# Ternary feed-forward stage: convolution by diagonal taps on TensorE, a running maximum on VectorE, scaling on GpSimd, batches interleaved

## The chip, the cores and the metric

The kernel is one program on one core of a Trainium2 chip. The metric is the device time of one execution in microseconds (us). The median of three executions of the kernel before is 7034.66 us (7031.77 to 7042.94).

## The reference

The program is a tower of four layers, each an attention and a feed-forward block, over 8 batches of 512 tokens with 256 features. The change touches one block, the feed-forward of the third layer (`L2_ffn`), which is added to the residual stream `h`:

```python
def act_quant(x):
    scale = 127.0 / jnp.clip(jnp.max(jnp.abs(x), axis=-1, keepdims=True), 1e-05)
    return jnp.clip(jnp.round(x * scale), -128, 127) / scale
def weight_quant(w):
    scale = 1.0 / jnp.clip(jnp.mean(jnp.abs(w)), 1e-05)
    return jnp.clip(jnp.round(w * scale), -1, 1) / scale
...
h = bit_linear(x, w1)                                   # 256 -> 1024
h = depthwise_conv1d(h.transpose(0, 2, 1), conv_w, conv_b)   # 3 taps along the tokens
h = h.transpose(0, 2, 1)
h = jax.nn.silu(h)
return bit_linear(h, w2)                                # 1024 -> 256
```

`bit_linear` multiplies the quantised activations (one scale for each token) by ternary weights (one scale for the matrix). `x` is the layer norm of `h`.

## The kernel before

Every block of the tower is a stage that ends in a barrier of all engines. `ternary_ffn` is the stage at hand. Features lie on the 128 partitions in the hidden part (8 tiles `j` of 128 hidden features, each 128 x 512 tokens), tokens lie on the partitions where `h` is read and written (4 tiles `q` of 128 tokens for each batch).

The setup loads four tensors, finds the mean size of both weight matrices and rounds them to -1, 0 and 1. Then a loop runs over the 8 batches, and each engine has its own copy of that loop with semaphores between them. Within a batch the steps are:

- VectorE normalises and quantises the input: `t_x` (L2288), its greatest absolute value for each token `t_amax` (L2290), the scales, and the rounded `t_xq` (L2309).
- The scale of each token must be spread over all partitions, since tokens are then on the free axis. VectorE writes four diagonal tiles `t_diag` (L2301), TensorE multiplies them by a matrix of ones into `t_SP` (L2380), and ScalarE copies that to `t_spread` (L2363 and L2369).
- TensorE transposes `t_xq` into `t_XT` (L2387), ScalarE copies it to `t_xqT` (L2361), and TensorE makes `t_H` (L2394) for one tile `j` after the other.
- For each `j` VectorE multiplies `t_H` by the spread scales into `t_hs` (L2314), and makes the convolution of the three taps in three instructions (L2320, L2322 and L2325) into `t_conv`. ScalarE applies silu with the bias into `t_s` (L2366).
- When all eight `t_s` are there, TensorE transposes them in 32 pieces into `t_TR` (L2402), and VectorE takes the greatest absolute value of each token from those (L2331). The scales are spread as before.
- VectorE multiplies `t_s` by the spread scales (L2341) and rounds to `t_sq` (L2342), eight times each.
- TensorE multiplies `t_sq` by the second weights into `t_O` (L2412). VectorE adds that to `h` (L2349) and takes the moments for the next norm (L114).

VectorE goes through all this for one batch before it starts the next. GpSimd does nothing in this stage.

## Time and profile before

| | |
|---|---|
| median of three executions | 7034.66 us |
| the profiled execution, its own time | 7033.76 us |
| its span in the profile | 7032.0 us |
| granted TensorE clock, mean over the span | 0.896 of full speed |
| busy share of the span: TensorE, VectorE, ScalarE, GpSimd | 83%, 49%, 39%, 8% |

The span is what the profiler sees from the first to the last instruction, and 1.8 us lie around it. The shares are means over stages that differ widely. The granted clock has two levels, 1.2 GHz (0.50) and 2.4 GHz (1.00), and a stretch's mean says how much of it ran at which. Busy time of TensorE is modelled from issue to the end of the pipeline, so consecutive matmuls overlap in it.

### The profile page before, as it was taken

To read this page: it belongs to the slowest core of one execution; us is meant where nothing else is said; L and a number is where in the kernel's file an instruction comes from. 1 tells how busy PE (TensorE), PEld (TensorE's weight loads), DVE (VectorE), ACT (ScalarE), POOL (GpSimd) and SP (SyncE) were. 2 spreads that over 40 slices of the span, in tenths; PEclk is the share of its full clock that TensorE was granted. 3 is DMA by queue.
4 is the path that set the end of the run, shared out by engine and by line. 5 is a ranking of instruction groups with operands and counts; after the bars stand their busy time and mean duration, and the time that the engine had idled before them with its cause. 6 is when DMAs were issued, how large, how long until landed. Compare 5 with 4: busy or idle time off the path is not lost. (4 is left out here: it accounts for less than half of the span.)

```text
span 7032.0 us, 87824 instructions
## 1 busy us (share of the span) xinstructions
PE 5842.4 (83%) x28490; PEld 3574.0 (51%) x28490; DVE 3456.0 (49%) x7185; ACT 2729.3 (39%) x5532; POOL 571.0 (8%) x904
## 2 busy tenths in 40 slices
PE   5999999489969999969999599994999934467766
PEld 3556555356635555535555467773566612244433
DVE  3434544222243453536666322223555577768887
ACT  3444544122234454425666200000455411167750
POOL 2000000101110000001111000000000000024430
PEclk9999999699979999969999699997999955588875
DMA  1000000029710000000000100000000000000000
GB/s 39 1 0 0 0 0 1 19 92 313 279 48 1 0 0 0 0 34 1 0 0 0 34 7 0 0 0 31 1 0 0 0 12 0 0 7 0 0 2 24
DMA packets 91385, 166.05 MB, mean 24 GB/s; under 512 B 30003, under 2 KB 58612, under 8 KB 91124
## 3 DMA queue, kind: packets, MB, share of 16 engines
q1 hardware_dynamic: 84084, 147.53, 6.2%
q0 software_dynamic: 7168, 16.80, 0.9%
q8 instruction: 76, 1.25, 0.1%
q14 instruction: 57, 0.47, 0.0%
HBM read 143.29 MB, written 21.02 MB: 23 GB/s over the span
## 5 line engine op out<-in xcount | busy, mean ns | idle before, releaser
L2693 DVE TENSOR_REDUCE a_negmax<-a_S 128x2 f32<-128x1024 f32 (+3 forms) x512 | 420.9, 822 | 845.8 <-PE a_S L2622 844.1
L2677 ACT ACTIVATE a_prob<-a_S,a_negmax 128x512 f32<-128x512 f32 (+3 forms) x1024 | 531.4, 527 | 134.5 <-DVE a_negmax L2693 132.9
L2620 PE MATMUL a_S<-a_kT,a_qT 72*128 72x512 f32 (+7 forms) x2048 | 544.3, 468 | 41.4 <-ACT a_prob L2677 31.5
L1818 PE MATMUL f1s_D<-f1s_down,f1s_hT 128*128 128x256 f32 x2304 | 501.5, 380 | 15.0 <-DVE f1s_hT L1746 15.0
L1818 PEld LDWEIGHTS f1s_D<-f1s_down,f1s_hT 128*128 128x128 f32 x2304 | 436.4, 190 | 86.8 <-issue 28.1
L949 POOL TENSOR_TENSOR a_weights<-a_weights,triT 128x128 f32<-128x128 f32 x512 | 258.5, 534 | 2542.6 <-DVE a_weights L1116 2542.6
L1006 DVE TENSOR_REDUCE a1f_negmax<-a1f_V 128x1 f32<-128x512 f32 x512 | 329.6, 686 | 229.0 <-PE a1f_V L1391 226.7
L2685 ACT ACTIVATE a_probT<-a_T 128x512 f32<-128x512 f32 x384 | 229.6, 598 | 486.3 <-PE a_T L2653 481.5
L1414 PE MATMUL a_A<-a_q_stacked,a_k_stacked 128*128 128x512 f32 (+3 forms) x1024 | 371.8, 408 | 25.3 <-ACT a_weights L1266 25.1
L2653 PE MATMUL a_T<-ident,a_prob 128*128 128x128 f32 x2560 | 349.9, 276 | 6.2 <-DVE a_prob L2711 5.6
L2620 PEld LDWEIGHTS a_S<-a_kT,a_qT 72*128 72x128 f32 (+1 forms) x2048 | 244.1, 188 | 203.4 <-ACT a_prob L2677 100.0
L1261 ACT ACTIVATE a1f_weights<-a1f_A 128x1024 f32<-128x1024 f32 x256 | 262.0, 1026 | 219.0 <-PE a1f_A L1417 218.3
L1006 DVE TENSOR_REDUCE a_negmax<-a_V 128x1 f32<-128x128 f32 (+3 forms) x512 | 233.4, 487 | 218.2 <-PE a_V L1394 209.3
L2711 DVE TENSOR_SCALAR a_prob<-a_prob,a_recip 128x512 f32<-128x512 f32 (+3 forms) x1024 | 328.9, 385 | 9.1
L2669 PE MATMUL a_O<-a_probT,a_v 128*64 128x512 f32 (+3 forms) x2048 | 303.9, 437 | 7.3 <-ACT a_probT L2685 4.7
L1266 ACT ACTIVATE a_weights<-a_A,a_nthr,a_itau 128x256 f32<-128x256 f32 (+3 forms) x512 | 284.8, 619 | 51.2 <-PE a_A L1414 48.0
L2653 PEld LDWEIGHTS a_T<-ident,a_prob 128*128 128x128 f32 x2560 | 275.4, 141 | 16.4 <-DVE a_prob L2711 6.6
L1765 DVE SCALAR_TENSOR_TENSOR h<-f1s_D,f_weight,h 128x256 f32 (+1 forms) x256 | 112.1, 480 | 334.1 <-PE f1s_D L1818 334.1
L1261 ACT ACTIVATE a_weights<-a_A 128x1024 f32<-128x1024 f32 (+3 forms) x256 | 180.4, 705 | 228.6 <-PE a_A L1419 225.9
L1414 PEld LDWEIGHTS a_A<-a_q_stacked,a_k_stacked 128*128 128x128 f32 x1024 | 195.3, 204 | 135.3 <-issue 64.1
L564 PE MATMUL a_S<-a_xT,a_dw 128*72 128x512 f32 x512 | 230.5, 612 | 0.0
L1414 PE MATMUL a1f_A<-a1f_q_stacked,a1f_k_stacked 128*128 128x512 f32 x512 | 226.6, 443 | 0.0
(471 smaller groups left out, 11006.6 us busy)
## 6 DMA issues: line engine op xcount, KB each, us to landing
moe_wg<-in_L_ffn_routed_gate_w SPq DMA_DIRECT2D x64, 512.0 KB, 5.8
moe_wu<-in_L_ffn_routed_up_w SPq DMA_DIRECT2D x64, 512.0 KB, 6.6
moe_wd<-in_L_ffn_routed_down_w SPq DMA_DIRECT2D x64, 512.0 KB, 5.8
moe_y_rows<-moe_y SPq DMA_DIRECT2D x64, 128.0 KB, 5.4
moe_x_rows<-f0s_xs SPq DMA_DIRECT2D x8, 512.0 KB, 2.9
f_saved<-h SPq DMA_DIRECT2D x1, 4096.0 KB, 13.3
f1s_down<-in_L_ffn_W_experts SPq DMA_DIRECT2D x8, 512.0 KB
r_old<-f_saved SPq DMA_DIRECT2D x8, 512.0 KB, 8.2
```

What stands on the lines that cost most here:

```text
L949: G.tensor_tensor(t, t, c.triT[:, :], ALU.mult).then_inc(masked, 1)
L1006: V.tensor_reduce(negmax[:, g % 2, g, 0, hh * QT + q:hh * QT + q + 1], s[:, 0:keys_of(q)], AX, ALU.max, negate=True).then_inc(v_free, 1)
L1261: X(weights[:, s % ring, 2 * pair:2 * pair + 2, q0:T], bank[:, :, q0:T], ACT.Exp).then_inc(a_free, 1)
L1266: last = X(weights[:, s % ring, hh, q0:T], bank[:, e, q0:T], ACT.Tanh, bias=nthr[:, h:h + 1], scale=itau[:, h:h + 1])
L1414: last = M(o[:, q0:T], stacked["k"][:, h, cols(k)], stacked["q"][:, h // 2, q0:T], start=True, stop=bool(squash))
L1818: last = nc.tensor.matmul(Dn[n_dn % 2][:, r * D:(r + 1) * D], hT[:, j, (q + r) * P:(q + r + 1) * P], down[i][e][:, j, :], start=j == 0, st ...
L2620: nc.tensor.matmul(s[:, e, 0:n], lhs(e, q), rhs(e)[:, 0:n], start=True, stop=False)
L2653: last = nc.tensor.transpose(self.t_bank(j, t)[:, i * P:(i + 1) * P], self.prob[:, j % 2, e, a:a + P], self.c.ident[:, :])
L2669: last = nc.tensor.matmul(self.O[64 * e:64 * (e + 1), k * P:T], v(e, k), self.columns(j, e, k), start=k == 0, stop=k == 2)
L2677: last = nc.scalar.activation(self.prob[:, j % 2, e, self.at[q]:self.at[q] + n], self.bank(b, (j, q))[:, e, 0:n], ACT.Exp, bias=self.negma ...
L2693: self.nc.vector.tensor_reduce(self.negmax[:, j % 2, q, :], self.bank(b, (j, q))[:, :, 0:(q + 1) * P], AX, ALU.max, negate=True).then_inc( ...
L2711: nc.vector.tensor_scalar(p, p, self.recip[:, j % 2, q, e:e + 1], None, ALU.mult).then_inc(self.p_ready, 1)
```

## The change

The function `ternary_ffn` is written anew; the rest of the program is the same. What it does:

- The convolution goes to TensorE. ScalarE makes 24 diagonal tiles `taps` once (one for each `j` and tap, the tap's weights on the diagonal), and `convolve` multiplies each by a shifted view of `hs`, accumulating three f32 products in PSUM tile `C`. Silu reads `C`.
- The transposes of all `s` are gone. ScalarE writes the absolute value of `s` to `size`, VectorE keeps a running maximum of the eight tiles in `peak`, and TensorE transposes only that (four pieces, into `t_SP`), from which VectorE takes each token's greatest value.
- The multiplication of `s` by the spread scales goes to GpSimd. VectorE keeps the rounding.
- The diagonal tiles for the spread scales are made by ScalarE.
- The loops are shifted against each other: while batch `b` goes through `hs`, convolution and silu, batch `b - 1` is scaled, rounded and multiplied by the second weights, and batch `b - 2` is added to `h`. Batches 0 and 1 stand ahead of the loop in VectorE's and TensorE's code, and the last batches' rest behind it. In the last batch GpSimd scales four of the eight tiles and VectorE the other four.
- The halo is cleared by two narrow memsets instead of one of the whole `hs`, and `w2` is rounded after the first batch's input instead of ahead of it.

The core of the diff:

```diff
+        @block.gpsimd
+        def _(pool):
+            G = nc.gpsimd
+
+            def scale_hidden(b, j):
+
+                pool.wait_ge(spread_ready, hidden_spread(b) + 1)
+                G.tensor_tensor(s[:, j, :], s[:, j, :], spread[:, 1, :], ALU.mult).then_inc(scaled, 1)
+
+            with pool.Fori(0, B - 1) as b:
+                for j in range(NH):
+                    scale_hidden(b, j)
+            for j in range(NH // 2):
+                scale_hidden(B - 1, j)
...
+            V.tensor_scalar(flat(cw[:, :, :]), flat(cw[:, :, :]), wmean[:, 0:1], None, ALU.mult).then_inc(cw_ready, 1)
             ch.link(V.reciprocal(winv[:, :], wmean[:, :]))
...
+            def token_scales(b, done):
+
+                lc = Links(done)
+                dve.wait_ge(tr_full, b + 1)
+                lc.link(V.tensor_reduce(amax[:, 1, :], SP_[:, :].rearrange("p (q n) -> p q n", q=QT), AX, ALU.max,
+                                        apply_absolute_value=True))
+                scales(lc.link, 1)
...
+            def raise_peak(b, j):
+
+                dve.wait_ge(size_ready, b * NH + j + 1)
+                if j == 0:
+                    if not is_first(b):
+                        dve.wait_ge(tr_full, b)
+                    V.tensor_copy(peak[:, :], size[:, j, :]).then_inc(peak_step, 1)
+                    return
+                dve.wait_ge(peak_step, b * NH + j)
+                V.tensor_tensor(peak[:, :], peak[:, :], size[:, j, :], ALU.max).then_inc(peak_step, 1)
...
+            def to_hidden(b, j):
+                n = b * NH + j
+                dve.wait_ge(h1_full, n + 1)
+                V.tensor_tensor(hs[:, j, 1:T + 1], H1[j % 2][:, :], spread[:, 0, :], ALU.mult).then_inc(h1_free, 1)
+
+            def quantise_hidden(b, j):
+                if j == 0 and not is_first(b):
+                    dve.wait_ge(o_full, b * 2)
+                dve.wait_ge(scaled, b * NH + j + 1)
+                V.tensor_scalar(sq[:, j, :], s[:, j, :], ROUND, ROUND, ALU.add, ALU.subtract).then_inc(sq_ready, 1)
...
+            def iteration(b):
+
+                done = 0 if is_first(b) else FRONT + 1 + (b - 1) * PER
+                inputs(b, done)
+                if is_first(b):
+                    ternary(1, w2f, w2q)
+                else:
+                    for j in range(EARLY, NH):
+                        raise_peak(b - 1, j)
+                    token_scales(b - 1, done + FRONT + 1)
+                dve.wait_ge(spread_ready, input_spread(b) + 1)
                 for j in range(NH):
-                    n = b * NH + j
-                    dve.wait_ge(S["h1_full"], n + 1)
-                    V.tensor_tensor(hs[:, j, 1:T + 1], H1[j % 2][:, :], spread[:, 0, :], ALU.mult
-                                    ).then_inc(S["h1_free"], 1)
-                    dve.wait_ge(S["h1_free"], n + 3)
-                    dve.wait_ge(S["s_ready"], n + 1)
-                    cv = conv[:, j % 2, :]
-                    steps = n * 2
-                    V.tensor_scalar(cv, hs[:, j, 1:T + 1], cw[:, j, 1:2], None, ALU.mult).then_inc(S["conv_step"], 1)
-                    dve.wait_ge(S["conv_step"], steps + 1)
-                    V.scalar_tensor_tensor(cv, hs[:, j, 0:T], cw[:, j, 0:1], cv, ALU.mult, ALU.add
-                                           ).then_inc(S["conv_step"], 1)
-                    dve.wait_ge(S["conv_step"], steps + 2)
-                    V.scalar_tensor_tensor(cv, hs[:, j, 2:T + 2], cw[:, j, 2:3], cv, ALU.mult, ALU.add
-                                           ).then_inc(S["conv_ready"], 1)
...
+                    to_hidden(b, j)
+                    if not is_first(b) and j > 0:
+                        quantise_hidden(b - 1, j - 1)
+                    if not is_early(b, 2):
+                        if j in (2, 4):
+                            residual(b - 2, j // 2 - 1)
+                        if j in (3, 5):
+                            moments(b - 2, j // 2 - 1)
+                    if j >= NH - EARLY:
+                        raise_peak(b, j - NH + EARLY)
+                if not is_first(b):
+                    quantise_hidden(b - 1, NH - 1)
+                    output_scales().then_inc(step, 1)
...
+            dve.wait_ge(spread_ready, hidden_spread(B - 1) + 1)
+            for i in range(NH // 2):
+                j = NH // 2 + i
+                V.tensor_tensor(s[:, j, :], s[:, j, :], spread[:, 1, :], ALU.mult).then_inc(scaled_here, 1)
+                if i:
+                    quantise_tail(j - 1, scaled_here, i)
+                quantise_tail(i, scaled, (B - 1) * NH + i + 1)
+            quantise_tail(NH - 1, scaled_here, NH // 2)
...
+            def diagonals(i, row, n):
+
+                act.wait_ge(scales_ready, n)
+                for q in range(QT):
+                    last = X(diag[:, i, q, :], c.ident[:, :], ACT.Copy, scale=row[:, q:q + 1])
+                last.then_inc(diag_ready, 1)
...
+            def silu(b, j):
+                n = b * NH + j
+                act.wait_ge(c_full, n + 1)
+                if not is_first(b):
+                    act.wait_ge(sq_ready, n - NH + 1)
+                X(s[:, j, :], C[j % 2][:, :], ACT.Silu, bias=cb[:, j:j + 1]).then_inc(s_ready, 1)
+
+            def sizes(b, j):
+
+                n = b * NH + j
+                act.wait_ge(s_ready, n + 1)
+                if not is_first(b):
+                    act.wait_ge(peak_step, n - NH + 1)
+                X(size[:, j, :], s[:, j, :], ACT.Abs).then_inc(size_ready, 1)
...
+            act.wait_ge(cw_ready, 1)
+            for j in range(NH):
+                for k in range(3):
+                    last = X(taps[:, j, k, :], c.ident[:, :], ACT.Copy, scale=cw[:, j, k:k + 1])
+                last.then_inc(taps_ready, 1)
...
                 for j in range(NH):
-                    act.wait_ge(S["conv_ready"], b * NH + j + 1)
-                    nc.scalar.activation(s[:, j, :], conv[:, j % 2, :], ACT.Silu, bias=cb[:, j:j + 1]
-                                         ).then_inc(S["s_ready"], 1)
-                act.wait_ge(S["sp_full"], b * 2 + 2)
-                nc.scalar.activation(spread[:, 1, :], SP_[:, :], ACT.Copy).then_inc(S["sp_free"], 1)
+                    silu(b, j)
+                    if j > 0:
+                        sizes(b, j - 1)
+                    if j == NH - 2 and not is_last(b):
+                        input_diagonals(b + 1)
+                sizes(b, NH - 1)
...
+            def token_peaks(b):
+                pe.wait_ge(peak_step, (b + 1) * NH)
+                pe.wait_ge(spread_ready, hidden_spread(b))
+                for q in range(QT):
+                    last = nc.tensor.transpose(SP_[:, q * P:(q + 1) * P], peak[:, q * P:(q + 1) * P], c.ident[:, :])
+                last.then_inc(tr_full, 1)
...
+            def iteration(b):
+                pe.wait_ge(xq_ready, b + 2)
...
+                last.then_inc(xt_full, 1)
+                spread_scales(0, input_spread(b))
+                if not is_early(b, 2):
+                    outputs(b - 2, 1)
+                if not is_first(b):
+                    token_peaks(b - 1)
+                pe.wait_ge(xt_free, b + 1)
...
-                    pe.wait_ge(S["h1_free"], b * NH + j + 1)
+                    if j == 2 and not is_first(b):
+                        spread_scales(1, hidden_spread(b - 1))
+                    pe.wait_ge(h1_free, b * NH + j + 1)
                     for k in range(KC):
                         last = M(H1[j % 2][:, :], w1q[:, k, j * P:(j + 1) * P], xqT[:, k, :], start=k == 0, stop=k == KC - 1)
...
+                    last.then_inc(h1_full, 1)
+                    if j >= BEHIND:
+                        convolve(b, j - BEHIND)
+                for j in range(NH - BEHIND, NH):
+                    convolve(b, j)
+                if not is_first(b):
+                    outputs(b - 1, 0)
+
+            def convolve(b, j):
+
+                n = b * NH + j
+                if is_first(b):
+                    pe.wait_ge(taps_ready, j + 1)
+                pe.wait_ge(h1_free, n + 3)
+                if not (isinstance(n, int) and n < 2):
+                    pe.wait_ge(s_ready, n - 1)
+                for k in (1, 0, 2):
+                    last = M(C[j % 2][:, :], taps[:, j, k, :], hs[:, j, k:k + T], start=k == 1, stop=k == 2)
+                last.then_inc(c_full, 1)
```

On VectorE the first place is the run over the hidden tiles and what follows it in a batch (`t_part` is the maximum out of the transposes, `t_amax` what the scales are made from). Before:

```order
L2314 TENSOR_TENSOR t_hs<-t_H,t_spread 128x512
L2320 TENSOR_SCALAR t_conv<-t_hs,t_cw 128x512
L2322 SCALAR_TENSOR_TENSOR t_conv<-t_hs,t_cw,t_conv 128x512
L2325 SCALAR_TENSOR_TENSOR t_conv<-t_hs,t_cw,t_conv 128x512
L2314 TENSOR_TENSOR t_hs<-t_H,t_spread 128x512
...
L2331 TENSOR_REDUCE t_part<-t_TR 128x1
L2334 TENSOR_REDUCE t_amax<-t_part 128x4
...
L2301 TENSOR_SCALAR t_diag<-ident,t_up 128x128 x4
...
L2341 TENSOR_TENSOR t_s<-t_s,t_spread 128x512
L2342 TENSOR_SCALAR t_sq<-t_s 128x512
```

After, in the loop:

```order
L2377 TENSOR_SCALAR t_xq<-t_x 128x1024
...
L2356 TENSOR_TENSOR t_peak<-t_peak,t_size 128x512
L2340 TENSOR_REDUCE t_amax<-t_SP 128x4
...
L2343 TENSOR_SCALAR t_up<-t_up 128x4
...
L2383 TENSOR_TENSOR t_hs<-t_H,t_spread 128x512
L2389 TENSOR_SCALAR t_sq<-t_s 128x512
L2383 TENSOR_TENSOR t_hs<-t_H,t_spread 128x512
L2389 TENSOR_SCALAR t_sq<-t_s 128x512
L2396 SCALAR_TENSOR_TENSOR h<-t_O,t_back,h 128x256
```

The three convolution instructions and the multiplication of `t_s` are gone from between the tiles; the rounding of the batch before and the addition to `h` of the batch before that stand there, and the maxima (`t_peak`) stand behind the next batch's `t_xq`.

On TensorE the second place is one turn of its loop. Before (the row of `t_H` stands eight times, that of `t_TR` eight times):

```order
L2380 MATMUL t_SP<-t_diag,ones 128x128 x4
L2387 MATMUL t_XT<-identb,t_xq 128x128 x8
L2394 MATMUL t_H<-t_xqT,t_w1q 128x512 x2
...
L2402 MATMUL t_TR<-ident,t_s 128x128 x4
...
L2380 MATMUL t_SP<-t_diag,ones 128x128 x4
L2412 MATMUL t_O<-t_w2q,t_sq 128x256 x32
```

After:

```order
L2573 MATMUL t_XT<-identb,t_xq 128x128 x8
L2549 MATMUL t_SP<-t_diag,ones 128x128 x4
L2565 MATMUL t_O<-t_w2q,t_sq 128x256 x16
L2556 MATMUL t_SP<-ident,t_peak 128x128 x4
L2587 MATMUL t_H<-t_xqT,t_w1q 128x512 x2
L2587 MATMUL t_H<-t_xqT,t_w1q 128x512 x2
L2549 MATMUL t_SP<-t_diag,ones 128x128 x4
L2587 MATMUL t_H<-t_xqT,t_w1q 128x512 x2
L2587 MATMUL t_H<-t_xqT,t_w1q 128x512 x2
...
L2605 MATMUL t_C<-t_hs,t_taps 128x512 x3
L2587 MATMUL t_H<-t_xqT,t_w1q 128x512 x2
L2605 MATMUL t_C<-t_hs,t_taps 128x512 x3
```

The 32 transposes became four (`t_SP<-ident,t_peak`), they and half of the outputs `t_O` moved ahead of the next batch's `t_H`, and three convolution products `t_C` follow each `t_H` from the fourth on. The product that spreads the hidden scales stands between the second and the third `t_H`.

## Rows read from the trace of the kernel before

**Rows 1.** Busy us of PE, PEld, DVE, ACT, POOL; granted clock; DMA; the ternary loop.
```profile
5661.00:6152.40 491.40, 200.59 (x832) 112.29 (x832) 366.86 (x728) 82.32 (x103) 0.00 (x0) 0.58 0.00 0
```

**Rows 2.** Timeline, setup and first batch, end of the last: start, duration, engine, line, idle before.
```profile
5643.04 3.48 DVE L2266 MEMSET t_hs<- 128x4112 f32 x1 [10.79 <-DMA t_cb<-in_L_ffn_conv_b]
...
5655.97 1.29 DVE L2275 TENSOR_SCALAR t_w2f<-t_w2f,t_winv 128x2048 f32<-128x2048 f32 x1
...
5660.84 0.41 DVE L2288 TENSOR_SCALAR t_x<-h,mean,rstd 128x256 f32 x1 [0.79 <-DVE t_cw L2278]
...
5667.75 0.69 DVE L2309 TENSOR_SCALAR t_xq<-t_x 128x1024 bf16<-128x1024 f32 x1
...
5670.73 2.85 PE L2394 MATMUL t_H<-t_xqT,t_w1q 128*128 128x512 bf16 x6 [1.20 <-ACT t_xqT L2361]
...
5671.80 0.69 DVE L2314 TENSOR_TENSOR t_hs<-t_H,t_spread 128x512 f32<-128x512 f32 x1 [3.36 <-PE t_H L2394]
...
5694.37 5.31 PE L2402 MATMUL t_TR<-ident,t_s 128*128 128x128 f32 x24 [7.29 <-ACT t_s L2366]
...
5703.78 1.16 PE L2380 MATMUL t_SP<-t_diag,ones 128*128 128x128 f32 x8 [2.52 <-DVE t_diag L2301]
...
5704.98 0.60 ACT L2369 ACTIVATE t_spread<-t_SP 128x512 f32<-128x512 f32 x1 [10.74 <-PE t_SP L2380]
...
5714.26 6.23 PE L2412 MATMUL t_O<-t_w2q,t_sq 128*128 128x256 bf16 x32 [9.31 <-DVE t_sq L2342]
...
5721.54 0.75 DVE L114 BATCH_NORM_STATS2 moments<-h  x2
...
5722.35 0.41 DVE L2288 TENSOR_SCALAR t_x<-h,mean,rstd 128x256 f32 x1
...
6151.63 0.75 DVE L114 BATCH_NORM_STATS2 moments<-h  x2
```

**Rows 3.** Groups of instructions in the ternary loop: busy us, mean ns, idle before.
```profile
L2341 DVE TENSOR_TENSOR t_s<-t_s,t_spread 128x512 f32<-128x512 f32 x64 | 43.9, 686 | 13.9 <-ACT t_spread L2369 13.9
...
L2331 DVE TENSOR_REDUCE t_part<-t_TR 128x1 f32<-128x512 f32 x64 | 42.7, 689 | 25.2 <-PE t_TR L2402 24.9
...
L2342 DVE TENSOR_SCALAR t_sq<-t_s 128x512 bf16<-128x512 f32 x64 | 27.4, 428 | 2.2
...
L2366 ACT ACTIVATE t_s<-t_conv,t_cb 128x512 f32<-128x512 f32 x64 | 46.2, 722 | 128.5 <-DVE t_conv L2325 128.5
```

**Rows 4.** Timeline of TensorE in the SwiGLU stage, f32 512 columns.
```profile
4741.25 1.88 PE L1808 MATMUL f1s_U<-f1s_xT,f1s_up 128*128 128x512 f32 x4
...
4744.68 1.88 PE L1808 MATMUL f1s_U<-f1s_xT,f1s_up 128*128 128x512 f32 x4
```

**Rows 5.** Groups on GpSimd by shape, whole span.
```profile
L928 POOL TENSOR_TENSOR a1f_k_raw<-a1f_k_raw,a1f_cos 128x512 f32<-128x512 f32 x16 | 20.5, 1280 | 35.8 <-ACT a1f_k_sw L1233 35.8
```

**Rows 6.** Groups on ScalarE by shape, SBUF to SBUF, last attention stage.
```profile
L1273 ACT ACTIVATE a_weights<-a_weights 128x512 f32<-128x512 f32 x31 | 19.6, 632 | 1.0
...
L1273 ACT ACTIVATE a_weights<-a_weights 128x128 f32<-128x128 f32 x31 | 9.6, 310 | 1.0
```

**Rows 7.** VectorE tensor-scalar groups by shape: alone, and beside GpSimd.
```profile
L2711 DVE TENSOR_SCALAR a_prob<-a_prob,a_recip 128x512 f32<-128x512 f32 x256 | 113.0, 484 | 4.5
...
L1120 DVE TENSOR_SCALAR a_weights<-a_weights,a_keep 128x512 f32<-128x512 f32 x31 | 21.0, 678 | 0.0
```

**Rows 8.** The view of rows 1: a burst of transposes in two parts, three other stages.
```profile
5694.40:5699.00 4.60, 4.60 (x20) 3.68 (x20) 2.77 (x4) 0.00 (x0) 0.00 (x0) 0.50 0.00 0
...
5699.10:5701.20 2.10, 1.76 (x13) 1.18 (x12) 1.77 (x3) 0.00 (x0) 0.00 (x0) 1.00 0.00 0
...
4060.00:4795.00 735.00, 713.57 (x2820) 529.44 (x2818) 179.55 (x385) 62.59 (x90) 0.00 (x0) 1.00 0.00 0
...
6195.00:6790.00 595.00, 476.35 (x2550) 287.60 (x2548) 479.38 (x1138) 477.22 (x914) 246.63 (x488) 0.89 0.00 0
...
6860.00:7030.00 170.00, 117.14 (x256) 65.98 (x256) 136.16 (x164) 9.56 (x16) 0.00 (x0) 0.50 0.07 23
```

More of the change, by code:

```diff
@@ L2253, in _, with is_first, is_last, is_early @@
+        BEHIND = 3
+        EARLY = 3
+        block = st.enter_context(nc.Block())
+        def is_first(b):
+            return isinstance(b, int) and b == 0
+        def is_last(b):
+            return isinstance(b, int) and b == B - 1
+        def is_early(b, count):
+            return isinstance(b, int) and b < count
+        def input_spread(b):
+            return 0 if is_first(b) else 2 * b - 1
+        def hidden_spread(b):
+            return 2 * B - 1 if is_last(b) else 2 * b + 2
         @block.sync
@@ new lines, in quantise_hidden, with residual @@
+            def quantise_hidden(b, j):
[3 more added lines that the diff above has]
+                V.tensor_scalar(sq[:, j, :], s[:, j, :], ROUND, ROUND, ALU.add, ALU.subtract).then_inc(sq_ready, 1)
+            def residual(b, i):
+                dve.wait_ge(o_full, b * 2 + i + 1)
+                for r in range(2):
+                    q = 2 * i + r
+                    rows = flat(c.h[:, ds(b * QT + q, 1), :])
+                    last = V.scalar_tensor_tensor(rows, O[i][:, r * D:(r + 1) * D], back[:, 1, q:q + 1], rows,
+                                                  ALU.mult, ALU.add)
+                last.then_inc(o_free, 1)
@@ new lines, in _ @@
+            iteration(0)
+            iteration(1)
+            with dve.Fori(2, B) as b:
+                iteration(b)
+            end = FRONT + 1 + (B - 1) * PER
+            for j in range(EARLY, NH):
+                raise_peak(B - 1, j)
+            token_scales(B - 1, end)
+            for i in range(QT // 2):
+                residual(B - 2, i)
+            for i in range(QT // 2):
+                moments(B - 2, i)
+            lc = Links(end + BACK)
+            lc.link(output_scales())
@@ L2356, in _ @@
+            for i in range(QT // 2):
+                moments(B - 1, i)
         @block.scalar
         def _(act):
[L2358 to L2369 removed]
+            X = nc.scalar.activation
@@ L2371, in _ @@
+            iteration(B - 1)
+            token_scales(B - 1)
         @block.tensor
@@ L2417 @@
+            iteration(0)
+            iteration(1)
+            with pe.Fori(2, B) as b:
+                iteration(b)
+            outputs(B - 2, 1)
+            token_peaks(B - 1)
+            spread_scales(1, hidden_spread(B - 1))
+            for i in range(QT // 2):
+                outputs(B - 1, i)
 BLOCK = 32
```

211 lines of the change are left out of this document (107 added, 104 removed).

## Prediction

> **What bounds it now.** I read the clock and busy time of the ternary loop first. Over its 491.4 us VectorE is busy 366.86, TensorE 200.59, ScalarE 82.32 and GpSimd nothing, at a granted clock of 0.58 [rows 1]. VectorE, at 75%, is the fullest, and the rest of the time it waits as well. The timeline of one batch shows why [rows 2]: the batch begins at 5660.84, the next at 5722.35, 61.5 us later, and no two batches overlap. Within it each engine waits for the next step of the same batch: TensorE has stood idle 7.29 us before the transposes and 9.31 before the outputs, ScalarE 10.74 before the spread scales. So the loop is a chain through one batch, carried mostly by VectorE, and TensorE's clock is low because it works in bursts. From VectorE's first work after the loads (5643.04) to the last moments (6151.63 + 0.75) it is 509.3 us [rows 2]. I take the other 6524.5 us of the profiled execution's 7033.8 as unchanged; its time stands 0.9 below the median, which I neglect.
>
> **What each engine does per batch after.** TensorE: an f32 product over 512 columns is two instructions; two groups of four follow each other in 4744.68 - 4741.25 = 3.43 us with one group between, that is 0.858 per product at full clock [rows 4]. The convolution is 24 such products, 20.6 us. A bf16 product of 512 columns takes a quarter of that, 0.215: 16 for the hidden tiles make 3.4, and 32 half as wide for the outputs 3.4 (the row shows 6.23 at a low clock [rows 2]). Two spreads of 1.0 each (1.16 with the end of the pipeline) and 12 transposes at about 0.11 (24 took 5.31, mostly at half clock) make 3.3 [rows 2]. Sum 30.7 at full clock, 61.4 at half.
>
> VectorE: eight multiplications into `t_hs` at 0.69, eight roundings at 0.43, seven maxima at 0.69 and a copy, which I price like a rounding [rows 3]: 14.2. The input from 5660.84 to 5668.44 is 7.6, less 0.8 for the diagonal tiles [rows 2]: 6.8. The token scales 0.69 and three small ones, 1.3; additions and moments 3.5 (estimated from 0.75 for two moments [rows 2]). With hand-overs of 0.03 on some 50 instructions: 27.3.
>
> ScalarE: eight silus at 0.72 [rows 3], eight absolute values at 0.63, eight diagonal tiles at 0.31 [rows 6], two spreads at 0.60 [rows 2], the copy of `t_xqT` 1.0: 15.5. GpSimd: eight at 1.28 [rows 5], 10.2. The 24 taps, 7.4 us of ScalarE, lie in the setup beside VectorE's rounding of the weights; if that cover were gone they would cost once, not per batch.
>
> So TensorE becomes the engine with most to do, and a batch can't be shorter than 30.7.
>
> **What TensorE still waits for.** Its queue is in order, so two places count. (a) After the transposes of `t_peak` VectorE reduces and makes scales, ScalarE makes four diagonal tiles, and only then can the spread between the second and the third hidden tile start. The same trip takes 2.52 now [rows 2]; diagonals on ScalarE cost 1.24 for 0.87, so 2.9, and two hidden tiles (0.9) cover part: 2.0 idle. Queued behind that spread are the other hidden tiles and all convolutions. (b) The transposes of `t_peak` wait for five maxima that VectorE does behind `t_xq`: 5 x 0.72 = 3.6, against TensorE's transposes, spread and half outputs of 3.0: with hand-overs about 0.9 idle. The rest is covered: VectorE has finished `t_hs` of the last tile four convolutions (10.3 us) and half of the outputs (1.7) before TensorE needs the next `t_xq`, and its own work in between, 2.4 and then 6.8 for the input, fits in 12.0. GpSimd's pace, 1.28 a tile, is below TensorE's, 3.0 a tile. A silu that overwrites `t_s` waits for the rounding of that tile in the batch before; that stands on VectorE behind `t_hs` of the next tile, while the tile's convolution stands on TensorE behind the third hidden tile after it, so VectorE has about two steps of TensorE's to spare, if the scaling by GpSimd is in time. Sum: 30.7 + 2.0 + 0.9 = 33.6.
>
> **The clock.** At half clock TensorE would be busy 61.4 of 62.3 us, and where it was busy 97% in a long stage (713.57 of 735) the clock was 1.00 [rows 8]. A diagonal operand seems no hindrance: the transposes here, which stream the identity, ran at 0.50 for 4.6 us of unbroken work and then at 1.00 [rows 8]. At full clock TensorE is busy 91%, with 3 us idle near each other. A stage with such gaps, busy 80%, had 0.89 [rows 8], that is 22% of the time at half. At 0.89 the 30.7 of work take 34.5, and with the 2.9 idle a turn is 37.4. I expect one short fall per batch, about half that way, 35.5, and less where the idle time covers some of it: I take 35.3.
>
> **The ports.** GpSimd and VectorE meet in the rounding and the maxima. A tensor-scalar of 128 x 512 takes 0.484 alone and 0.678 beside GpSimd [rows 7], so a meeting costs 0.2: eight of them, 1.6 us on VectorE, which has 7 to spare. The Trainium skill, SBUF — State Buffer, section "Who interferes with whom", speaks against the change here: it says that the port pair that the two engines share is an exclusive lock, so that the second blocks for the whole of the first. By that rule a rounding could wait for a whole multiplication, and the second rival would be the forecast; the lengthening by 0.19 in rows 7 is far less than such a wait.
>
> **The sum.** (1) From 5643.04 to the first `t_hs` it is 28.8 now. The memset of 3.48 becomes two narrow ones (-3.3); rounding `w2` (three of 1.29 to 1.23) moves into a wait of 3.36 and sticks out by 0.4 (-3.4); the diagonals go (-0.8) [rows 2]: 21.3. (2) Batch 0 has no outputs and no trip (a), but starts at half clock: 20.6 + 3.4 + 1.9, and 5 for the climb and the filling: 31. (3) Six turns of 35.3: 212. (4) From the last batch's first `t_hs`: 2.0 idle, a spread 1.0, six hidden tiles and the convolutions 23.2; outputs of the batch before, 3.4; transposes and trip (a) to the spread, 5.4, with nothing beside it; then eight tiles shared by VectorE (four multiplications, eight roundings, 6.5) and GpSimd (four, 5.1), side by side or in turn, 9; outputs 5 (6.23 at a low clock); the second half's addition and moments 2.7. That is 52. Total 316, against 509.3: 193 less, 7033.8 - 193 = **6841 us**.
>
> **Rivals.**
> *The clock falls as in the attention stage.* For it: gaps of 2 us beside weak work. A turn is 37.4, with (2) 33 and (4) 55: 21 + 33 + 224 + 55 = 333, so 6858.
> *VectorE with GpSimd becomes the bound.* If each multiplication on GpSimd shuts VectorE out, 27.3 + 10.2 + 2.0 of trip = 39.5 a turn, (4) 58: 21 + 32 + 237 + 58 = 348, so 6873. Against it: the 0.19 of rows 7. It decides where VectorE's waits pass 8 us a turn.
> *TensorE stays at half clock, slower than before.* If diagonal taps or the gaps keep the clock at 0.50, a turn is 62.3, (1) 22, (2) 54, (4) 82: 532, so 7056. For it: the last stage is busy 117.14 of 170 at 0.50 throughout [rows 8]. Against it: 98% busy here. It decides from a turn of about 59 us, where less than a tenth of the work runs at full clock.
> *The batches don't overlap as written*, because a wait in some queue holds the next batch back: each turn then adds part of the 12 us that VectorE works behind the last `t_hs`; 45 a turn would give 6902. Against it: the order of the queues above.
>
> **Chances.** The forecast, 6820 to 6850, 0.55; the clock rival 0.20; the VectorE rival 0.13; no overlap 0.05; half clock 0.07. The lower end: no meetings at the ports and no fall of the clock, 33.0 a turn and (4) 47: 21 + 29 + 198 + 47 = 295, 6819, and a few us for durations that are rounded up, 6812. The upper end takes in the VectorE rival and somewhat more: 6890. A measurement of this kernel can tell about 0.2%, 14 us, from no change. Every case but half clock is faster: 0.92; within 0.2% needs a mixture, 0.01; slower 0.07.
>
> **What would show it.** Right: turns of 33 to 37 us from one first `t_x` to the next, in the ternary loop a granted clock over 0.85, `t_C` groups of three at 2.6 us, TensorE's longest waits for the diagonal tiles (about 2 us) and for `t_peak` (about 1), GpSimd near 1.3 us a tile, and a stretch of about 315 us. Wrong: `t_C` groups of 5 us (the clock); VectorE's roundings or maxima well over 0.7 (the ports); TensorE waiting for `t_hs` or `t_xq` by several us (VectorE).

## The result and the profile after

The changed kernel takes 6847.64 us (6841.14 to 6847.88) against 7034.66 before: a ratio of 0.9729, 95% interval 0.9707 to 0.9751. Beside later runs it was 6847.12 against 7041.13, 0.9728 (0.9713 to 0.9743). The forecast was 6841 with a range of 6812 to 6890.

The total hides how well the stage itself can be measured. From the issue of its first load to the end of its last moments it took 519.5 us before (5632.88 to 6152.38) and 317.0 after (5641.64 to 5958.61), 202.5 less. The span shrank by 186.0 only, from 7031.97 to 6845.93: in these two profiles the stages that the change doesn't touch took 16.5 us more, more on that below.

The loop after, by busy time of TensorE, its weight loads, VectorE, ScalarE and GpSimd, with the granted clock: first from the first batch's input to the end of the stage (to be held against [rows 1]), then one turn, two pieces of it, and the last batch's scaling.

```profile
5661.20:5958.60 297.40, 260.91 (x992) 139.42 (x992) 213.53 (x415) 118.10 (x228) 80.46 (x60) 0.92 0.00 0
...
5769.50:5803.60 34.10, 32.22 (x124) 17.29 (x124) 25.53 (x52) 14.20 (x28) 10.58 (x8) 0.95 0.00 0
...
5770.70:5773.90 3.20, 3.20 (x10) 1.71 (x10) 0.40 (x1) 0.60 (x1) 1.70 (x2) 0.50 0.00 0
5774.10:5804.60 30.50, 28.59 (x115) 15.16 (x115) 24.98 (x51) 13.63 (x26) 8.69 (x7) 1.00 0.00 0
...
5941.00:5950.60 9.60, 0.00 (x0) 0.00 (x0) 9.53 (x13) 0.01 (x1) 6.00 (x4) 0.51 0.00 1
```

TensorE is busy 88% of the time where it was 41% before, and the granted clock is 0.92 where it was 0.58. A turn lasts 34.1 us. TensorE's clock stands at 0.50 (1.2 GHz) in a short stretch, the third row, and at 1.00 in the rest, the fourth.

The timeline of the changed kernel (start, duration, engine, line, idle before): the setup, the turn of 5769.50 at its beginning, and the end of the stage.

```profile
5650.95 0.20 DVE L2301 MEMSET t_hs<- 128x8 f32 x2 [9.94 <-DMA t_cb<-in_L_ffn_conv_b]
...
5661.22 1.76 DVE L2363 TENSOR_SCALAR t_x<-h,mean,rstd 128x256 f32<-128x256 f32 x4 [0.34 <-DVE t_w1q L2314]
...
5670.98 2.83 DVE L2383 TENSOR_TENSOR t_hs<-t_H,t_spread 128x512 f32<-128x512 f32 x4 [0.18 <-PE t_H L2587]
...
5768.64 1.28 ACT L2477 ACTIVATE t_diag<-ident,t_up 128x128 f32<-128x128 f32 x4 [2.99 <-DVEq L2344]
...
5769.97 1.52 PE L2549 MATMUL t_SP<-t_diag,ones 128*128 128x128 f32 x8 [1.91 <-ACT t_diag L2477]
...
5772.20 2.49 POOL L2287 TENSOR_TENSOR t_s<-t_s,t_spread 128x512 f32<-128x512 f32 x2 [23.11 <-ACT t_spread L2482]
...
5773.43 4.09 POOL L2287 TENSOR_TENSOR t_s<-t_s,t_spread 128x512 f32<-128x512 f32 x3
...
5773.50 1.47 DVE L2389 TENSOR_SCALAR t_sq<-t_s 128x512 bf16<-128x512 f32 x1 [3.33 <-POOL t_s L2287]
5774.90 0.68 DVE L2383 TENSOR_TENSOR t_hs<-t_H,t_spread 128x512 f32<-128x512 f32 x1
...
5941.12 1.78 DVE L2458 TENSOR_TENSOR t_s<-t_s,t_spread 128x512 f32<-128x512 f32 x1
...
5950.64 5.74 PE L2565 MATMUL t_O<-t_w2q,t_sq 128*128 128x256 bf16 x32 [10.26 <-DVE t_sq L2411]
...
5957.21 1.40 DVE L112 BATCH_NORM_STATS2 moments<-h 128x6 f32<-128x256 f32 x4
```

Four steady turns held such a fall of the clock, and in them TensorE waits for one thing only, the diagonal tiles. The view of its waits lists nothing else over these four turns (us in total, times, longest):

```profile
PE t_SP L2549 <- ACT t_diag L2477: 7.6, 4, 1.9
```

One steady turn had no fall. Its row, and TensorE's waits in it, where a short one for `t_hs` comes to light:

```profile
5735.60:5768.90 33.30, 30.71 (x124) 16.39 (x124) 25.55 (x52) 14.20 (x28) 10.58 (x8) 1.00 0.00 0
...
PE t_SP L2549 <- ACT t_diag L2477: 1.9, 1, 1.9
PE t_H L2587 <- DVE t_hs L2383: 0.7, 1, 0.7
```

TensorE's work and its waits make up the whole turn: 30.7 + 1.9 + 0.7 = 33.3.

Rounding beside GpSimd is worth a closer look: GpSimd's second instruction runs from 5773.43 to 5774.69, the rounding starts 0.07 behind its start and ends 0.28 behind its end. So VectorE stood until GpSimd had finished, and `t_hs` right after it, which reads PSUM, did not (0.68 beside GpSimd's third). The groups in the stage (busy us, mean ns of one, idle before):

```profile
L2605 PE MATMUL t_C<-t_hs,t_taps 128*128 128x512 f32 x384 | 174.0, 599 | 0.0
L2287 POOL TENSOR_TENSOR t_s<-t_s,t_spread 128x512 f32<-128x512 f32 x60 | 80.5, 1376 | 1849.0 <-ACT t_spread L2482 1849.0
...
L2389 DVE TENSOR_SCALAR t_sq<-t_s 128x512 bf16<-128x512 f32 x56 | 47.0, 839 | 23.5 <-POOL t_s L2287 23.5
...
L2383 DVE TENSOR_TENSOR t_hs<-t_H,t_spread 128x512 f32<-128x512 f32 x64 | 42.9, 680 | 12.1 <-PE t_H L2587 9.6 <-DVE t_up L2343 2.3
...
L2458 DVE TENSOR_TENSOR t_s<-t_s,t_spread 128x512 f32<-128x512 f32 x4 | 4.9, 1221 | 0.1
```

A rounding takes 0.839 in the mean, against 0.428 in [rows 3]. The multiplication that VectorE keeps in the last batch takes 1.22 in the mean against 0.686: 1.78 and 1.75 for the two that met GpSimd's, 0.68 for the two behind them.

### The profile page after: what moved, and what is told of

Its sections match the earlier page's. It is cut to its first block and busy times, and to the rows that moved or that the text cites. A ratio compares the mean times of both kernels' runs of the same rounds, so it can differ in the third digit from the quotient of the medians.

```text
span 6845.9 us, 87865 instructions
## 1 busy us (share of the span) xinstructions
PE 5913.0 (86%) x28650; PEld 3607.1 (53%) x28650; DVE 3294.0 (48%) x6870; ACT 2766.4 (40%) x5669; POOL 650.7 (10%) x964
## 5 line engine op out<-in xcount | busy, mean ns | idle before, releaser
L1266 ACT ACTIVATE a_weights<-a_A,a_nthr,a_itau 128x256 f32<-128x256 f32 (+3 forms) x512 | 284.5, 618 | 48.9 <-PE a_A L1414 45.5
L2287 POOL TENSOR_TENSOR t_s<-t_s,t_spread 128x512 f32<-128x512 f32 x60 | 80.5, 1376 | 1849.0 <-ACT t_spread L2482 1849.0
```

Of the source, the lines that this page charges most:

```text
L1266: last = X(weights[:, s % ring, hh, q0:T], bank[:, e, q0:T], ACT.Tanh, bias=nthr[:, h:h + 1], scale=itau[:, h:h + 1])
```

## The experiments

Twelve kernels ran. "Turn" is from one batch's first `t_hs` to the next one's in the steady loop, "stage" as above, "rest" the span less the stage, that is work which no kernel here changes. Two turns stand where the clock fell in some turns (the longer ones) and not in others, or where the turns alternate (e5). The ratio is to the kernel before, run beside each.

| kernel | turn | stage | rest | median | ratio (95%) |
|---|---|---|---|---|---|
| before | 61.4 | 519.5 | 6512.5 | 7034.7 | |
| before, again | 61.4 | 520.1 | 6510.0 | 7031.9 | |
| changed | 33.3, 34.1 | 317.0 | 6529.0 | 6847.6 | 0.9729 (0.9707 to 0.9751) |
| changed, again | 33.3, 34.1 | 315.5 | 6528.9 | 6847.1 | 0.9728 (0.9713 to 0.9743) |
| e1 diagonals one by one | 32.7 | 306.1 | 6529.1 | 6836.4 | 0.9704 (0.9691 to 0.9718) |
| e2 filled wait | 33.3 | 312.8 | 6519.5 | 6836.5 | 0.9715 (0.9702 to 0.9728) |
| e3 scaling on VectorE | 32.6, 34.1 | 312.3 | 6509.1 | 6833.2 | 0.9709 (0.9696 to 0.9722) |
| e4 two taps | 31.4, 32.0 to 32.3 | 289.8 | 6520.9 | 6812.7 | one run |
| e5 all but the convolution | 48.9, 50.0 | 422.5 | 6518.6 | 6940.3 | 0.9855 (0.9840 to 0.9871) |
| e6 convolution alone | 64.8 | 544.9 | 6531.7 | 7071.3 | 1.0040 (1.0025 to 1.0056) |
| e7 e1 and e3 | 31.9 | 300.5 | 6518.3 | 6819.1 | 0.9686 (0.9672 to 0.9699) |
| e8 e7, a tile on VectorE | 32.9 to 33.8 | 303.3 | 6521.5 | 6824.6 | 0.9691 (0.9677 to 0.9704) |
| e9 outputs in the wait | 32.5 | 306.3 | 6523.9 | 6832.2 | 0.9706 (0.9693 to 0.9720) |
| e10 e9 and e1 | 32.1 | 302.3 | 6522.9 | 6827.1 | 0.9697 (0.9684 to 0.9710) |

**The same kernels again (r_before, r_after).**

> The kernel before, unchanged, for the spread of stages that no edit touches. Theory 1 (they vary from execution to execution, and the 16 us that the other stages of the changed kernel took more are of that kind): the first attention stage (1145.3 us in the profile of before, 1148 to 1154 in eight others) and the last one (665.1; 666 to 675 in the others) come out at other values than in the first profile of this kernel, by 2 to 9 us, the ternary stage within 1 of 519.5. Rival (the change costs the other stages that time): within 1 us of the first profile everywhere.

> The changed kernel, unchanged, beside the others on one chip. Theory 1: turns of 33.3 without a fall of the clock and 34.1 with one, ternary stage from first load to last moments 313 to 317 us, first and last attention stages at other values than in the first profile; 6840 to 6850. Rival: the same 6848 and the same attention stages within 1 us.

The rest moved between 6509 and 6532 over the fourteen profiles: the smallest is that of a variant of the changed kernel (e3), the largest that of a variant of the kernel before (e6). The five runs of e3 alone lay between 6823.25 and 6840.79.

Neither expectation held as written. From its first load to its last product the first attention stage took 1150.14 and 1149.99 before, 1153.03 and 1152.49 in the changed kernel; the last one, counted the same way, 666.55 and 668.21 before, 674.02 and 673.99 after. So in these two stages the repeats came out within 1.7, nearer than theory 1 says. But the third attention stage, from its first load to that of the ternary stage, took 781.25 and then 777.03 before, and the rival has no room for 4.2.

Still, the change as such doesn't cost the other stages 16.5. The variants e2 and e10 took 1150.04 and 1149.87 in the first attention stage, as the kernel before does, and e3 666.46 in the last. The profiled executions of before were also among its quickest. By the medians of the runs beside each other the changed kernel is 194.0 faster (7041.13 less 6847.12) and its stage 204.6 shorter (520.1 less 315.5), so some 10 go lost elsewhere. That is as much as the interval of the ratio leaves open (0.0015 to either side, 10.6 us). The same reckoning gives 10 for e1, but less than 1 for e3 and nothing for e7. What sets the rest stays open. The stage repeats within 1.5 us, and the experiments are judged by it.

**e1: hand over each diagonal tile as it is made.**

```diff
-                    last = X(diag[:, i, q, :], c.ident[:, :], ACT.Copy, scale=row[:, q:q + 1])
-                last.then_inc(diag_ready, 1)
+                    X(diag[:, i, q, :], c.ident[:, :], ACT.Copy, scale=row[:, q:q + 1]).then_inc(diag_ready, 1)
...
-                pe.wait_ge(diag_ready, n + 1)
                 for q in range(QT):
+                    pe.wait_ge(diag_ready, n * QT + q + 1)
```

> The changed kernel, but each of the four diagonal tiles of a spread is handed to TensorE as it is made, not all four together. A turn of the loop takes 34.1 us now, and TensorE waits 1.91 in it for the diagonals; the first is ready 0.96 before the last. Theory 1 (TensorE is the bound, so a turn is its work, its waits and the falls of its clock): the spread ends 0.8 us sooner, a turn takes 33.3, or 32.5 if the shorter wait also keeps the clock from falling; with the end of the stage 7 to 13 us less, 6835 to 6841 against 6848, TensorE's longest wait about 1.0. Theory 2 (VectorE with GpSimd sets the pace behind the spread): the turn stays 34.1, and TensorE waits the 0.8 for t_hs instead.

Turns of 32.66, no fall of the clock in any of them, stage 10.8 less than in the changed kernel. TensorE's waits over three turns (us in total, times, longest):

```profile
PE t_SP L2548 <- ACT t_diag L2477: 3.1, 3, 1.0
PE t_H L2586 <- DVE t_hs L2383: 2.1, 3, 0.7
```

Theory 1 holds: half of the wait is gone, and with it the clock's fall. The second wait, which the low clock had covered, is 0.70.

**e2: fill the wait with work whose result isn't used.**

```diff
                     if j == 2 and not is_first(b):
+                        for fill in range(32):
+                            nc.tensor.transpose(XT[:, 0:P], xq[:, 0, 0:P], c.identb[:, :])
                         spread_scales(1, hidden_spread(b - 1))
```

> The changed kernel with 32 bf16 transposes (about 1.7 us, their result is not used) on TensorE in the place where it waits 1.91 us for the diagonals. Theory 1 (the granted clock falls to 0.50 for 3.4 us in a turn because of this wait): no fall in the turns, a turn of 33.3 as in the two turns that had no fall, some 5 us less in all, 6843. Rival (the fall comes from the kind of work there, spreads and hidden tiles, or from the whole share of idle time): the clock falls as before, a turn of 34.1 or, if the extra work outlasts the wait, 34.3; 6848 to 6850.

Six turns of 33.32 to 33.46, all at a clock of 1.00, though nothing that is needed comes sooner. So without the wait the same spreads and tiles bring no fall, and a fall costs 0.8 us a turn here (34.1 less 33.3). The wait doesn't bring one every time: a turn of the changed kernel and two of its repeat had the 1.91 at a clock of 1.00, and so had four of six in e4.

**e3: scaling on VectorE again.**

```diff
-                dve.wait_ge(scaled, b * NH + j + 1)
+                dve.wait_ge(spread_ready, hidden_spread(b) + 1)
+                V.tensor_tensor(s[:, j, :], s[:, j, :], spread[:, 1, :], ALU.mult).then_inc(scaled, 1)
+                dve.wait_ge(scaled, b * NH + j + 1)
```

The same stands for all eight tiles of the last batch, and GpSimd's program is gone.

> The changed kernel with the scaling of t_s on VectorE again, GpSimd idle. Roundings beside GpSimd took 0.88 to 1.47 us, those alone 0.41, so VectorE loses about 3.4 us of a turn in meetings and gains 8 x 0.69 = 5.5 of work: 27.7 busy of 34.1 instead of 25.6. Theory 1 (TensorE is the bound): turns stay at 34.1 within 0.4, every rounding 0.41 to 0.43, the last batch's scaling and rounding 8.9 us instead of 9.5; 6845 to 6850. Theory 2 (the offload to GpSimd carries part of the gain): turns of 36 to 39.6, 6862 to 6890. Rival 3 (the meetings at the ports cost more than the offload gives): turns shorter by up to 0.7, 6842.

VectorE's two groups now (as in [rows 3]):

```profile
L2374 DVE TENSOR_TENSOR t_s<-t_s,t_spread 128x512 f32<-128x512 f32 x64 | 43.7, 683 | 11.5 <-ACT t_spread L2464 11.4
...
L2376 DVE TENSOR_SCALAR t_sq<-t_s 128x512 bf16<-128x512 f32 x64 | 27.3, 427 | 2.2
```

Turns at full clock took 32.6 instead of 33.3: TensorE's wait of 0.70 for `t_hs` is gone, as rival 3 has it; the rounding ahead of that `t_hs` had taken 1.47 for 0.41, and this delay of 1.06 alone is longer than the wait. Where the clock fell they took 34.1 again, so the stage gained 3 to 5 us only. In the last batch eight multiplications and eight roundings on VectorE alone took 8.6 us (5924.52 to 5933.11); shared with GpSimd they took 9.5 (5941.09 to 5950.58). The offload brings nothing here, in the loop or behind it.

**e4: two taps of three.**

```diff
-                for k in (1, 0, 2):
-                    last = M(C[j % 2][:, :], taps[:, j, k, :], hs[:, j, k:k + T], start=k == 1, stop=k == 2)
+                for k in (1, 0):
+                    last = M(C[j % 2][:, :], taps[:, j, k, :], hs[:, j, k:k + T], start=k == 1, stop=k == 0)
```

> The changed kernel without the third tap of the convolution, so that 16 and not 24 f32 products a batch are left (the output is another function). Theory 1 (TensorE is the bound): 6.9 us less of its work a turn; VectorE, 25.6 busy with a wait of 3.3 for GpSimd, comes next, so 28 to 30 a turn and 6805 to 6815. Theory 2 (VectorE with GpSimd sets the pace): turns near 34, 6845. Rival 3 (with more idle time the clock falls for much of the turn): 30 to 33 a turn with a granted clock under 0.85.

This kernel leaves out a third of the convolution. 6.9 us less for TensorE shortened the turn by 1.9 at full clock (33.3 to 31.4), less than theory 1 said. A turn that ran at 1.00 throughout, TensorE's waits over four turns, and VectorE's two longest in the turn of the first row:

```profile
5784.40:5815.80 31.40, 24.57 (x107) 13.01 (x108) 25.61 (x52) 14.21 (x28) 10.59 (x8) 1.00 0.00 0
...
PE t_XT L2573 <- DVE t_xq L2377: 8.4, 4, 2.1
PE t_SP L2549 <- ACT t_diag L2477: 7.6, 4, 1.9
PE t_H L2587 <- DVE t_hs L2383: 7.2, 11, 1.6
...
DVE t_sq L2389 <- POOL t_s L2287: 2.9, 1, 2.9
DVE t_amax L2340 <- PE t_SP L2556: 0.8, 1, 0.8
```

TensorE waits for VectorE at `t_XT` and `t_H`, yet VectorE is busy 25.61 of 31.4. What binds, by these waits, is VectorE's path through a turn: its work plus the 2.9 that it waits for GpSimd's first tile, 0.8 for the transposes of `t_peak`, and some 2 of shorter waits and hand-overs. So the next bound lay at 31.4, much nearer than VectorE's busy time tells; e8 tries it from the other side.

**e5: all of the change but TensorE's convolution.** The three instructions of the kernel before stand behind `t_hs`, and silu reads `t_conv`.

```diff
                 V.tensor_tensor(hs[:, j, 1:T + 1], H1[j % 2][:, :], spread[:, 0, :], ALU.mult).then_inc(h1_free, 1)
+                V.tensor_scalar(cv, hs[:, j, 1:T + 1], cw[:, j, 1:2], None, ALU.mult).then_inc(conv_step, 1)
+                V.scalar_tensor_tensor(cv, hs[:, j, 0:T], cw[:, j, 0:1], cv, ALU.mult, ALU.add).then_inc(conv_step, 1)
+                V.scalar_tensor_tensor(cv, hs[:, j, 2:T + 2], cw[:, j, 2:3], cv, ALU.mult, ALU.add).then_inc(c_full, 1)
...
-                        convolve(b, j - BEHIND)
```

> The changed kernel with the convolution on VectorE, in the three instructions that the kernel before has (0.49 + 0.75 + 0.75 us a tile); all else as changed, the interleaving of batches too. It tells what the interleaving gives without TensorE's convolution. Theory 1 (either part alone gives less, and VectorE is the bound here): VectorE is busy 25.6 + 8 x 2.0 = 41.6 a turn, with its waits 44 to 47; the stage from the first load to the last moments takes 370 to 395 us, between 317 (changed) and 519.5 (before); 6905 to 6925 in all. Rival (without steady work TensorE runs at half clock, and its waits make the chain longer): turns of 50 or more, 6950 and up.

A turn took 48.9 to 50.0, between the two theories. One turn, the two largest groups in it, and VectorE's longest wait:

```profile
5798.40:5847.30 48.90, 16.91 (x75) 9.36 (x76) 43.14 (x75) 13.67 (x25) 12.19 (x8) 0.58 0.00 0
...
L2393 DVE SCALAR_TENSOR_TENSOR t_conv<-t_hs,t_cw,t_conv 128x512 f32<-128x512 f32 x8 | 7.8, 972 | 0.3
L2391 DVE SCALAR_TENSOR_TENSOR t_conv<-t_hs,t_cw,t_conv 128x512 f32<-128x512 f32 x8 | 7.8, 971 | 0.3
...
DVE t_amax L2341 <- PE t_SP L2561: 2.6, 1, 2.6
```

VectorE, busy 88%, is the bound as theory 1 has it, and it was sized too low: of the sixteen instructions with two inputs in SBUF the four that met GpSimd took 1.63 and the others 0.75, so 0.97 in the mean, and the path's waits came on top, 2.6 of them for the transposes of `t_peak` on TensorE. Theory 1's total failed with it (6905 to 6925, stage 370 to 395).

**e6: the convolution on TensorE in the kernel before, nothing else.**

```diff
...
+                    for k in (1, 0, 2):
+                        last = M(TR[j % 2][:, :], taps[:, j, k, :], hs[:, j, k:k + T], start=k == 1, stop=k == 2)
+                    last.then_inc(S["conv_ready"], 1)
...
-                    V.tensor_scalar(cv, hs[:, j, 1:T + 1], cw[:, j, 1:2], None, ALU.mult).then_inc(S["conv_step"], 1)
-                    V.scalar_tensor_tensor(cv, hs[:, j, 0:T], cw[:, j, 0:1], cv, ALU.mult, ALU.add
-                                           ).then_inc(S["conv_step"], 1)
...
```

> The kernel before with only the convolution moved to TensorE (24 diagonal taps, three f32 products a tile, silu reads PSUM); batches one after the other as before, transposes of s and the scaling on VectorE as before. Theory 1 (before, a batch is a chain, and TensorE's products stand in it in place of VectorE's instructions): VectorE's 8 x 2.0 = 16 us and the rest of its 22.4 us over the tiles give way to 8 x 3.0 = 24 on TensorE at full clock and 48 at half; with a few us at half clock ahead of the climb a batch takes 63 to 72 instead of 61.4, 10 to 80 us more in all, 7050 to 7120. Rival (VectorE's time is the bound before, so taking 16 us from it shortens each batch): 46 to 50 a batch, 6910 to 6945.

Five batches, and what VectorE waited for in them:

```profile
5811.00:6135.00 324.00, 210.62 (x751) 115.44 (x760) 151.98 (x336) 50.87 (x66) 0.00 (x0) 0.76 0.00 0
...
DVE t_hs L2314 <- PE t_H L2398: 98.1, 41, 3.6
```

VectorE is busy 47% of the time instead of 75%, the clock is 0.76 instead of 0.58, and the kernel is slower by 0.4%: a batch takes 64.8 instead of 61.4. In a chain the work only changes its place. Of the two parts, then, the convolution alone adds 25 us to the stage, all the rest alone (e5) takes off 97, and both together take off 202.5.

**e7: e1 and e3 together.** The diff is the sum of theirs.

> The changed kernel with two edits together: each diagonal tile handed over as it is made, and the scaling on VectorE (GpSimd idle). Apart they gave turns of 32.66, and 32.6 where the clock did not fall. Theory 1 (TensorE is the bound, so its waits add up): the first keeps 1.03 of the 1.91 wait and the clock up, the second takes the wait of 0.70 for t_hs: a turn of 31.9 to 32.0, stage from first load to last moments 301 us (changed 317.0), granted clock 1.00 in the turns. Rival (VectorE, 27.7 busy and waiting for the spread, is next and close): 32.5 or more, a wait for t_hs or t_xq of its own on TensorE.

By its stage, 300.5, the fastest of those that compute the whole block, at 0.9686 of the time before. One turn, and TensorE's waits over four:

```profile
5760.20:5792.00 31.80, 30.81 (x123) 16.63 (x124) 27.70 (x59) 14.23 (x28) 0.00 (x0) 1.00 0.00 0
...
PE t_SP L2530 <- ACT t_diag L2459: 4.1, 4, 1.0
```

30.81 of work and 1.03 of wait are the turn.

**e8: e7 with the first tile's convolution on VectorE.**

```diff
                     to_hidden(b, j)
+                    if j == 1:
+                        convolve_first(b)
...
-                        convolve(b, j - BEHIND)
+                        convolve(b, j - BEHIND + 1)
```

`convolve_first` is the three instructions of e5 for tile 0, whose silu reads their result.

> The two edits of the kernel ahead of this one, and the convolution of one tile of eight (the first of each batch) back on VectorE, where VectorE waits for the spread of the hidden scales. TensorE has 2.57 us less work a turn, VectorE 2.0 more. Theory 1 (the work can be shared until both are full): VectorE is busy 29.7 and the wait for the spread is filled, TensorE 28.1 with a wait of 1.0: turns of 30 to 31, stage 284 to 292 us, 8 to 15 less than without it. Rival (VectorE's path through a turn, which took 31.4 with two taps, is already the bound): turns of 32 and more, no gain, TensorE waiting for t_hs, t_xq and t_peak in place of work.

The rival held: turns of 32.9 to 33.8. VectorE was busy 29.50 of 33.8, and TensorE waits for it at the input instead of working:

```profile
PE t_XT L2571 <- DVE t_xq L2364: 5.2, 2, 2.6
```

Falls of the clock are back, too, at four of the five waits of 2.6 in the steady turns. So e7, with 31.9 a turn, leaves little room on either path.

**e9 and e10: work that was there anyway in the wait.** e10 adds the edit of e1.

```diff
                 spread_scales(0, input_spread(b))
-                if not is_early(b, 2):
-                    outputs(b - 2, 1)
                 if not is_first(b):
                     token_peaks(b - 1)
...
+                    if j == 2 and not is_early(b, 2):
+                        outputs(b - 2, 1)
                     if j == 2 and not is_first(b):
                         spread_scales(1, hidden_spread(b - 1))
```

> The changed kernel with one call moved on TensorE: the half of the outputs of two batches ago (1.91 us) stands between the second hidden tile and the spread of the hidden scales, where TensorE waits 1.91 us, and no longer ahead of the transposes of t_peak. The maxima end 0.05 us ahead of where these transposes then start at the earliest. Theory 1 (TensorE is the bound and the wait is covered): 1.6 of the 1.91 go, the clock stays up: turns of 31.6 to 31.9, stage from first load to last moments 299 to 302 us. Rival (VectorE's path through the turn, 31.4 with two taps, or a new wait of the transposes for t_peak takes its place): 32.3 and more, with that wait at 0.7 or more.

> The edit of the kernel ahead of this one and each diagonal tile handed over as it is made. Theory 1: the spread ends earlier by 0.3 to 0.8, GpSimd starts as much earlier, and the wait of 0.70 for t_hs shrinks: turns of 30.9 to 31.3, which is TensorE's own work, stage 295 to 298 us, 3 to 6 less than with the moved outputs alone and 3 to 5 less than the best so far (300.5). Rival (the maxima are the last to come, so nothing behind them shortens the turn, or VectorE's ring of about 31.1 to 31.4 binds): 31.4 to 31.9, within 2 us of the best so far.

e9 is 10.7 us shorter in the stage than the changed kernel, with no fall of the clock, but its turn is 32.5 and not 31.7. TensorE's waits over four turns of e9:

```profile
PE t_H L2587 <- DVE t_hs L2383: 2.8, 4, 0.7
PE t_SP L2556 <- ACT t_spread L2482: 2.8, 4, 0.7
```

The second is new, and not at `t_peak`, where the expectation looked for it: the transposes write the same PSUM tile `t_SP` as the spread ahead of them, and that tile is free only when ScalarE has copied it; the outputs had covered the copy. e10 has both waits as well, 0.7 each, where theory 1 had the one for `t_hs` shrink: an earlier spread lets GpSimd start earlier, but TensorE reaches the fifth hidden tile earlier by as much. Its turn of 32.1 lies above both theories'. Only taking GpSimd out of the path (e3, e7) removed that wait.

## Why the prediction was right, step by step

It was right in its mechanism. That its sum came so near is in part luck: two errors cancelled. The terms from VectorE's first work before, which stands 10.16 us behind the first load's issue, to the last moments:

| term | forecast | measured |
|---|---|---|
| (1) to the first `t_hs` | 21.3 | 29.34 - 10.16 = 19.2 |
| (2) the first batch | 31 | 30.2 |
| (3) six turns | 212 | 204.2 |
| (4) the last batch and the end | 52 | 53.2 |
| sum | 316 | 306.8 |
| rest, against before | 0 | +16.5 |

- **TensorE's work: right.** 30.7 was forecast, 30.71 measured in the turn at full clock; the turns follow from it until VectorE's path binds (e4, e8).
- **The waits: right in size, one in the wrong place.** (a), the trip for the diagonals, is 1.91 for 2.0. (b), for `t_peak`, is not there in the steady turns; in its place stood 0.70 for `t_hs`, behind a rounding that GpSimd held up (e3), and only in turns without a fall. At full clock that made 33.3 for the 33.6 forecast.
- **The clock: right that it falls for a short while in most turns, the price too high.** I priced half the way to 0.89, 1.7 us in each turn; a fall costs 0.8 (e2), the mean clock of a turn with one is 0.95, and one of the six turns had none. This is the term that was mis-sized: 6 of the 8 us that (3) was too high. The other 2 are the waits.
- **The setup: saved 2.1 more than forecast.** VectorE's first work stood 9.31 behind the first load's issue, 0.85 less than before; why isn't shown. The w2 rounding moved into a wait as worked out. The four `t_x` run back to back in 1.76 (they took from 5660.84 to 5663.29 before): in the batches that stand in the loop the waits of 0.3 between them are still there, and the first batch's code no longer stands in it.
- **The ports: wrong, and covered.** I took 0.2 a meeting from [rows 7], 1.6 a batch. A rounding that meets GpSimd takes up to 1.47 for 0.41; it stands until GpSimd's instruction has ended. The Trainium skill, SBUF — State Buffer, section "Who interferes with whom", says just that of VectorE instructions in a two-port mode, which it says a tensor-scalar can enter, and also that a VectorE instruction with two SBUF inputs contends with GpSimd's reads while one with at most one, outside the two-port modes, does not. The trace agrees: in the last batch multiplications with two inputs in SBUF took 1.78 and 1.75 beside GpSimd, and `t_hs`, with one, 0.68 beside it. What a batch loses to it is 3.4 us (eight roundings at 0.839 for 0.41), twice the forecast, but under the 8 from which the rival was to decide. By the prediction's own sign, roundings well over 0.7, this part was wrong; the maxima, at 0.687, met nothing. It doesn't show in VectorE's busy time, 25.5 a turn where the forecast had 25.8 before hand-overs, because the work itself was priced too high: e7, whose VectorE is busy 27.70 with eight more multiplications of 0.68 and no GpSimd, puts it at 22.2.
- **The last batch: right in sum.** (4) took 53.2 for 52; its scaling and rounding 9.5 for 9.
- **Half clock, and no overlap:** neither came; the clock stood at 1.00 over most of the diagonal products, and turns overlapped as written. (By the sum's own terms 45 a turn would have given 6899, not 6902.)
- **The rest unchanged: the step that failed in size.** It was 16.5 us more, against 9.2 less in the terms, and so the time came out 7 above the forecast. The profile of before is among the three lowest of fourteen in this, and 16.5 is within their spread of 23; by medians it is about 10 (above).

## What to carry to other kernels

When a chain through one item is turned into a pipeline, moving work to another engine and overlapping belong together: alone, the one lost 25 us and the other gained 97, together they gained 202.5. (The 97 are those of the shift of the batches with the running maximum, ScalarE's diagonal tiles and GpSimd's scaling; but for the last, which gains nothing (e3), no run takes these apart.) Find the next bound from an engine's path through a turn (its work, its waits for others and the hand-overs), not from its busy share; here the second bound stood 2 us behind the first while VectorE looked idle a quarter of the time. And measure a local change in its own stage: that repeated within 1.5 us where the rest of the program moved by over 20.

## What the runs showed that I had not expected

- A wait of 1.91 on TensorE was followed by a fall of the clock in 11 of 17 turns of the changed kernel, its repeat and e3, and in two of six in e4, although TensorE waits there for more than 6 us in a turn. Waits of 1.03 (e1, e7), 0.9 (e2) or twice 0.7 (e9) were followed by one in no turn. What decides whether a given wait brings a fall isn't shown. A turn with such a fall took 34.12 to 34.15 both in the changed kernel, whose turn without one is 33.3, and in e3, where it is 32.6: a fall costs 0.8 in the one and 1.5 in the other.
- VectorE's and GpSimd's instructions hold each other up by about a whole instruction: a rounding took up to 1.47 for 0.41, a multiplication on VectorE up to 1.78 for 0.68, and GpSimd's own up to 1.71 for 1.26. Sharing sixteen instructions between them in the last batch took longer (9.5) than VectorE alone (8.6).
